# Feed-forward of a three-part block: float32 products in place of split float16 halves

## The chip, the cores and the metric

The kernel runs on one core of a Trainium2 chip. The metric is the device time of one execution in microseconds (us); the median of three runs is 2263.87 us (2255.55 to 2277.88). Its engines work side by side and wait for one another by semaphores: TensorE (PE, with its weight loads as PEld), VectorE (DVE), ScalarE (ACT), GpSimd (POOL), and SyncE (SP), which here only issues DMAs.

## The reference, cut to what matters

The input is 32 sequences of 512 rows of 256 float32 values, 16384 rows in all. It passes through a feed-forward layer of experts, causal attention, and the same feed-forward layer again, each behind a layer norm and added to its input (the feed-forward by half). The change touches the feed-forward alone:

```python
xn = x_flat * rsqrt(mean(x_flat * x_flat) + EPS) * norm_weight   # 16384 rows of 256
probs = softmax(xn @ router_w.T + router_b)                      # 8 experts
gates, idx = top_k(probs.T, T // e)                              # each expert takes 2048 rows
xe = xn[idx]
hmid = gelu(einsum('ech,efh->ecf', xe, fc1_w) + fc1_b)           # 256 -> 1024
ye = einsum('ecf,ehf->ech', hmid, fc2_w) + fc2_b                 # 1024 -> 256
out = zeros.at[flat_idx].add(ye * gates)                         # then over the sum of gates
```

## The kernel before, in words

The program has four stages, parted by barriers (`stage_end`): a scan that normalises all rows and makes the router's logits, feed-forward layer 0, attention, feed-forward layer 1. A feed-forward layer first searches each expert's threshold (`route`), then runs `ffn`: 8 experts with 4 chunks of 512 rows each, 32 chunks a layer, numbered n; E is the expert, c the chunk within it, `E % 2` and `n % 2` pick a buffer of two.

For each chunk GpSimd gathers 512 rows of `z_d` into `xe` by their numbers, gathers the gates' weights, and later scatters the result with an add (12 indirect DMAs a chunk). `z_d` holds rows that are already normalised, but for the norm weight. TensorE multiplies in float16: a float32 value is kept as two float16 halves, high and low, and `split3` makes a product of three matmuls (high x high, high x low, low x high; lines 1314 to 1316). All splits are made by ScalarE (the high half, a scaled copy) and VectorE (the low half, the value less the high one): of the rows (`rows_hi`, `rows_lo`, tile `xs`), of both weight matrices (`w1_hi`, `w1_lo`, `w2_hi`, `w2_lo`, out of the staging tiles `w1_st` and `w2_st`), and of the hidden values (`gelu` writes `hf` and then `hid_h`; `hidden_lo` writes `hid_l`). The first weights take the norm weight with them (`nws`, times 64). SyncE turns the split rows with DMA transposes (`columns`, line 399) into `xt`, the layout in which 256 lies on the partitions.

fc1 of a chunk makes 8 blocks of 128 hidden features by 512 rows, over two halves of the depth of 256: 8 x 2 x 3 = 48 matmuls of 512 columns, into PSUM banks 2, 3 and 7 in turn. fc2 makes 4 blocks of 128 rows by 256 columns over 8 parts of the depth of 1024: 4 x 8 x 3 = 96 matmuls of 256 columns, into banks 4 and 5. The order is written out by hand: in turn m every engine runs a loop over t of 0 to 3, and TensorE does fc1 blocks 2t and 2t+1 of chunk m, then fc2 block t of chunk m-1. In an expert's first two chunks it also does a `pick` for the next expert (4 matmuls of 128 columns, line 1462), which finds that expert's row numbers out of a table `tile_of` that VectorE makes (`tiles`, lines 1092 to 1094). VectorE adds the second bias (`y_bias`, `yb`), ScalarE scales by the gate (`y_out`, `ys`).

The scan stage makes two small matrices in float32 (`attention_weights`, lines 1320 to 1327 of TensorE's program), which the change leaves alone:

```python
for a, c, b in ((0, 1, 4), (2, 3, 5)):
    for m in range(KD):
        for k in range(KD):
            last = pe.matmul(bank(b)[:, m * D:(m + 1) * D], wst[:, a, k, m * P:(m + 1) * P], wst[:, c, k, :],
                             start=(k == 0), stop=(k == KD - 1))
```

Here KD is 2, P 128 and D 256. Its float32 transposes by TensorE stand at line 1357 (scan) and line 1508 (attention, 10 for each of 32 sequences).

## Time and profile before

| | us |
|---|---|
| median of 3 runs | 2263.87 |
| the profiled execution's own time | 2258.29 |
| its span in the trace | 2256.6 |
| feed-forward layer 0, first fc1 to last fc2 | 738.5 |
| feed-forward layer 1, the same | 733.1 |
| granted TensorE clock, mean of the span | 0.931 |

The profile is of one execution. A group of its rows stands for all instructions of one line, engine, operation and shape; "mean ns of one" is a record's length, and the records of TensorE overlap. The idle time beside a group is what the engine waited just before it, with what ended the wait; "issue" means that nothing in the profile did.

### The profile page before, as it was taken

To read this page: it belongs to the slowest core of one execution; us is meant where nothing else is said; L and a number is where in the kernel's file an instruction comes from. 1 tells how busy PE (TensorE), PEld (TensorE's weight loads), DVE (VectorE), ACT (ScalarE), POOL (GpSimd) and SP (SyncE) were. 2 spreads that over 40 slices of the span, in tenths; PEclk is the share of its full clock that TensorE was granted. 3 is DMA by queue.
4 is the path that set the end of the run, shared out by engine and by line. 5 is a ranking of instruction groups with operands and counts; after the bars stand their busy time and mean duration, and the time that the engine had idled before them with its cause. 6 is when DMAs were issued, how large, how long until landed. Compare 5 with 4: busy or idle time off the path is not lost. (4 is left out here: it accounts for less than half of the span.)

```text
span 2256.6 us, 40866 instructions
## 1 busy us (share of the span) xinstructions
PE 1939.7 (86%) x14740; PEld 1337.4 (59%) x14740; DVE 1390.5 (62%) x3900; ACT 1427.6 (63%) x2800; POOL 1224.7 (54%) x1366
## 2 busy tenths in 40 slices
PE   4733899999999999779999999228899999999997
PEld 4631556566666666547777777115565666666665
DVE  6978654555554543358888888787554545455532
ACT  6955556566565665368888887445565666666654
POOL 4302676576766666544444443024766667666665
PEclk9556999999999999989999999659999999999999
DMA  8894354464655443435555553213554645456443
GB/s 288 297 303 137 88 98 92 80 122 80 101 108 92 83 78 64 80 92 153 152 155 153 159 153 104 86 42 102 96 95 87 116 84 98 86 93 106 77 65 47
DMA packets 354059, 259.03 MB, mean 115 GB/s; under 512 B 229440, under 2 KB 333120, under 8 KB 353600
## 3 DMA queue, kind: packets, MB, share of 16 engines
q1 hardware_dynamic: 296512, 189.12, 30.1%
q0 software_dynamic: 57344, 67.29, 19.5%
q8 instruction: 117, 1.92, 0.3%
q14 instruction: 86, 0.70, 0.1%
HBM read 121.03 MB, written 101.71 MB: 99 GB/s over the span
## 5 line engine op out<-in xcount | busy, mean ns | idle before, releaser
L1127 DVE SCALAR_TENSOR_TENSOR hid_l<-hf,hid_h 128x512 f16<-128x512 f32 x512 | 354.8, 697 | 483.6 <-ACT hid_h L635 372.5
L1316 PE MATMUL ps<-w_h,hid_l 128*128 128x256 f16 x2048 | 559.0, 273 | 13.1 <-issue 13.0
L1314 PE MATMUL ps<-w_h,hid_h 128*128 128x256 f16 x2048 | 559.0, 273 | 6.9 <-issue 5.6
L1315 PE MATMUL ps<-w_l,hid_h 128*128 128x256 f16 x2048 | 559.0, 273 | 5.7 <-issue 5.5
L723 ACT ACTIVATE hf<-ps,b 128x512 f32<-128x512 f32 x512 | 344.7, 673 | 170.4 <-remote 106.9
L1314 PE MATMUL ps<-xt,w_h 128*128 128x512 f16 x1024 | 396.9, 388 | 28.3 <-DMA xt<-xs 15.0
L1315 PE MATMUL ps<-xt,w_h 128*128 128x512 f16 x1024 | 396.7, 387 | 4.9 <-issue 4.9
L1316 PE MATMUL ps<-xt,w_l 128*128 128x512 f16 x1024 | 395.9, 387 | 1.4 <-issue 1.2
L550 POOL DMA_INDIRECT xe<-z_d,tok x256 | 269.7, 1054 | 231.7 <-DVE gate_at L1114 152.2
L635 ACT ACTIVATE ys<-yb,weight 128x256 f32<-128x256 f32 x256 | 128.3, 507 | 387.6 <-DVE yb L1145 300.3
L635 ACT ACTIVATE hid_h<-hf 128x512 f16<-128x512 f32 x512 | 322.6, 630 | 16.3
L570 POOL DMA_INDIRECT x_d<-ys,tok x128 | 215.9, 1686 | 162.3 <-ACT ys L635 126.8
L560 POOL DMA_INDIRECT weight<-gate_d,gate_at x256 | 253.5, 990 | 86.6 <-issue 77.5
L570 POOL DMA_INDIRECT out<-ys,tok x128 | 215.9, 1687 | 152.7 <-ACT ys L635 118.7
L1314 PEld LDWEIGHTS ps<-w_h,hid_h 128*128 128x128 f16 x2048 | 200.5, 98 | 67.4 <-issue 12.5
L1315 PEld LDWEIGHTS ps<-w_l,hid_h 128*128 128x128 f16 x2048 | 200.5, 98 | 60.6 <-issue 13.8
L1316 PEld LDWEIGHTS ps<-w_h,hid_l 128*128 128x128 f16 x2048 | 200.5, 98 | 35.6 <-issue 12.7
L1145 DVE TENSOR_TENSOR yb<-ps,b_now 128x256 f32<-128x256 f32 x256 | 107.5, 420 | 165.1 <-remote 123.5
L1314 PEld LDWEIGHTS ps<-xt,w_h 128*128 128x128 f16 x1024 | 102.0, 100 | 137.3 <-issue 27.6
L1316 PEld LDWEIGHTS ps<-xt,w_l 128*128 128x128 f16 x1024 | 101.9, 100 | 132.1 <-issue 17.1
L1315 PEld LDWEIGHTS ps<-xt,w_h 128*128 128x128 f16 x1024 | 101.8, 99 | 98.7 <-issue 11.3
L506 POOL TENSOR_TENSOR nt<-mv,minus_one 128x4 f32<-128x4 f32 (+1 forms) x80 | 16.2, 202 | 241.5 <-DVE mv L903 232.9
(279 smaller groups left out, 3722.0 us busy)
## 6 DMA issues: line engine op xcount, KB each, us to landing
w_st<-fc_t SPq DMA_DIRECT2D x32, 1024.0 KB
xin<-x SPq DMA_DIRECT2D x32, 512.0 KB, 5.3
z_d<-zz SPq DMA_DIRECT2D x32, 512.0 KB, 3.6
xa<-x_d SPq DMA_DIRECT2D x32, 512.0 KB, 4.5
out<-x SPq DMA_DIRECT2D x32, 512.0 KB, 5.2
z_d<-z SPq DMA_DIRECT2D x32, 512.0 KB, 6.1
xe<-z_d,tok POOLq DMA_INDIRECT x256, 3.2
xt<-xs SPq DMA_TRANSPOSE x256
```

Of the source, the lines that this page charges most:

```text
L506: steps.done(pool.tensor_tensor(minus_m, m, minus_one[:, 0:n, :], ALU.mult))
L550: pool.indirect_dma_start(xe[:, n % 2, t, :], None, rows, bass.IndirectOffsetOnAxis(ap=tok[:, E % 3, k:k + 1].bitcast(U32), axis=0)).then_ ...
L560: pool.indirect_dma_start(weight[:, E % 3, k:k + 1], None, gate_d, bass.IndirectOffsetOnAxis(ap=gate_at[:, E % 3, k:k + 1].bitcast(U32), a ...
L570: pool.indirect_dma_start(acc, bass.IndirectOffsetOnAxis(ap=tok[:, E % 3, k:k + 1].bitcast(U32), axis=0), ys[:, n % 2, t, :], None, comput ...
L635: return act.activation(dst, src, ACT.Copy, **kw)
L723: act.activation(hf[:, f % HF, :], bank(FC1[f % 3]), ACT.Gelu, bias=b1[:, e, f:f + 1], scale=1.0 / WS).then_inc(s_gelu, 1)
L1127: dve.scalar_tensor_tensor(hid_l[:, n % 2, f, :], hf[:, f % HF, :], HS, hid_h[:, n % 2, f, :], ALU.mult, ALU.subtract).then_inc(s_hl, 1)
L1145: dve.tensor_tensor(yb[:, n % 2, t, :], bank(4 + t % 2)[:, 0:D], b2_now[:, n // NC % 2], ALU.add).then_inc(s_yb, 1)
L1314: pe.matmul(dst, lh, rh, start=first, stop=False)
L1315: pe.matmul(dst, lh, rl, start=False, stop=False)
L1316: return pe.matmul(dst, ll, rh, start=False, stop=last)
```

## The change

The feed-forward products are made in float32 by single calls of `matmul`, two where there were six for a block of fc1, eight where there were 24 for a block of fc2. The halves, their tiles (`w1_st`, `w2_st`, `b2_st` and the `_h` and `_l` tiles), the scalings by 64 and 16, and all instructions that made them go. Weights are loaded by DMA straight into `w1` and `w2`, each of two float32 buffers for the experts in turn; the second bias too. `rows_lo`, `hidden_lo`, `w1_lo`, `w2_lo` and `b2_rows` are gone from VectorE's program, and `ginv` is scaled by 0.5 alone. Rows are turned by TensorE: 8 float32 transposes a chunk of `xe` into PSUM bank 1 (bank 4 for half of a layer's first chunk), from which ScalarE (half 0) and VectorE (half 1) copy them to `xt`, multiplied by the norm weight. `gelu` writes the float32 tile `hid` that fc2 reads.

```diff
-        xs = sb("xs", [P, TG, 2, D], F16, shared)
-        xt = sb("xt", [P, 2, 2, KD, S], F16, shared)
-        hf = sb("hf", [P, HF, S], F32, shared)
-        hid_h = sb("hid_h", [P, 2, KF, S], F16, shared)
-        hid_l = sb("hid_l", [P, 2, KF, S], F16, shared)
+        xt = sb("xt", [P, 2, KD, S], F32, shared)
+        hid = sb("hid", [P, 2, KF, S], F32, shared)
...
                 def w1_in(E):
-                    wait(sp, s_w1, KD * E)
-                    sp.dma_start(w1_st[:, :, :], fc1_t[E - E0].rearrange("(k p) f -> p k f", p=P)).then_inc(s_w1d, 16)
+                    wait(sp, s_h, KF * NC * (E - 1))
+                    sp.dma_start(w1[:, E % 2], fc1_t[E - E0].rearrange("(k p) f -> p k f", p=P)).then_inc(s_w1d[E % 2], 16)
 
                 def w2_in(E):
-                    wait(sp, s_w2, 4 * E)
-                    wait(sp, s_b2, E)
-                    sp.dma_start(w2_st[:, :, :], fc2_t[E - E0].rearrange("(k p) d -> p k d", p=P)).then_inc(s_w2d, 16)
-                    sp.dma_start(b2_st[:, :], fc2_b[E - E0].rearrange("(a d) -> a d", a=1).broadcast_to([P, D])).then_inc(s_b2d, 16)
-
-                def columns(n):
-                    wait(sp, s_h, KF * (n - 1))
-                    for t in range(TG):
-                        sp.wait_ge(s_xsl, TG * n + t + 1)
-                        sp.dma_start_transpose(xt[:, n % 2, :, :, t * P:(t + 1) * P].rearrange("p h k s -> p (h k) s"),
-                                               xs[:, t].rearrange("p h d -> p (h d)")).then_inc(s_xt[n % 2], 16)
...
+                w2_in(E0 + 1)
                 sp.wait_ge(s_gate, layer + 1)
                 sp.dma_start(gate_d.rearrange("(e t p) a -> t e (p a)", e=NE, p=P), gate[:, :, :]).then_inc(s_gate_d, 16)
-                w2_in(E0 + 1)
-                for m in range(1, LAST):
-                    n, ahead = N0 + m, (N0 + m) // NC + 2
-                    if 3 <= m + 1 < LAST:
-                        columns(n + 1)
-                    if ahead < E0 + NE:
-                        if n % NC == 2:
-                            w1_in(ahead)
-                        if n % NC == 3:
-                            w2_in(ahead)
+                for E in range(E0 + 2, E0 + NE):
+                    w1_in(E)
+                    w2_in(E)
...
-                    wait(pool, s_xsl, TG * (n - 1))
+                    wait(pool, s_xp, KD * (n - 1))
...
-                def rows_hi(n):
-                    if n > N0:
-                        act.wait_ge(s_xe[n % 2], landed_rows(n))
-                    wait(act, s_xt[(n - 1) % 2], 16 * TG * ((n - 1) // 2 + 1) if n > 0 else 0)
-                    for t in range(TG):
-                        if n == N0:
-                            act.wait_ge(s_first[t], 16 * (layer + 1))
-                        copy(xs[:, t, 0, :], xe[:, n % 2, t, :]).then_inc(s_xsh, 1)
+                def columns(n):
+                    act.wait_ge(s_xp, KD * n + (2 if n == N0 else 1))
+                    wait(act, s_h, KF * (n - 1))
+                    copy(xt[:, n % 2, 0, :], bank(1), scale=nw[:, 0:1]).then_inc(s_xta, 1)
 
                 def gelu(n, f):
                     e = n // NC - E0
                     if f == 0:
                         wait(act, s_y, TG * (n - 1))
                     act.wait_ge(s_h, KF * n + f + 1)
-                    wait(act, s_hl, KF * n + f - (HF - 1))
-                    act.activation(hf[:, f % HF, :], bank(FC1[f % 3]), ACT.Gelu, bias=b1[:, e, f:f + 1],
-                                   scale=1.0 / WS).then_inc(s_gelu, 1)
-                    act.wait_ge(s_gelu, KF * n + f + 1)
-                    copy(hid_h[:, n % 2, f, :], hf[:, f % HF, :], scale=HS).then_inc(s_hh, 1)
-
-                def w1_hi(E, k):
-                    if k == 0:
-                        act.wait_ge(s_w1d, 16 * (E + 1))
-                        wait(act, s_h, KF * NC * (E - 1))
-                    copy(w1_h[:, E % 2, k, :], w1_st[:, k, :], scale=nws[:, k:k + 1]).then_inc(s_w1h, 1)
-
-                def w2_hi(E, h):
-                    if h == 0:
-                        act.wait_ge(s_w2d, 16 * (E + 1))
-                        wait(act, s_y, TG * NC * (E - 1))
-                    part = slice(h * KF // 4, (h + 1) * KF // 4)
-                    copy(w2_h[:, E % 2, part, :], w2_st[:, part, :], scale=WS).then_inc(s_w2h, 1)
+                    act.activation(hid[:, n % 2, f, :], bank(FC1[f % 3]), ACT.Gelu, bias=b1[:, e, f:f + 1]).then_inc(s_gelu, 1)
...
-                        if t == 0 and m + 1 < LAST:
-                            rows_hi(n + 1)
-                        if ahead < E0 + NE:
-                            if c == 1 and t % 2 == 1:
-                                w1_hi(ahead, t // 2)
-                            if c == 2:
-                                w2_hi(ahead, t)
+                        if t == 1 and m + 1 < LAST:
+                            columns(n + 1)
...
+                def columns(n):
+                    dve.wait_ge(s_xp, KD * (n + 1))
+                    wait(dve, s_h, KF * (n - 1))
+                    dve.tensor_scalar(xt[:, n % 2, 1, :], bank(4 if n == N0 else 1), nw[:, 1:2], None, ALU.mult).then_inc(s_xtd, 1)
 
                 def y_bias(n, t):
                     dve.wait_ge(s_y, TG * n + t + 1)
                     wait(dve, s_ys, TG * (n - 2) + t + 1)
                     if n % NC == 0 and t == 0:
-                        dve.wait_ge(s_b2, n // NC + 1)
+                        dve.wait_ge(s_b2d[n // NC % 2], 16 * (n // NC // 2 + 1))
                     dve.tensor_tensor(yb[:, n % 2, t, :], bank(4 + t % 2)[:, 0:D], b2_now[:, n // NC % 2], ALU.add).then_inc(s_yb, 1)
...
-                for h in range(4):
-                    w2_lo(E0, h)
                 for m in range(LAST + 1):
                     n = N0 + m
                     ahead, c = n // NC + 1, n % NC
                     if more and c == 0 and m > 0:
                         tiles(ahead - E0, ahead)
                     for t in range(TG):
-                        if m < LAST:
-                            hidden_lo(n, 2 * t)
-                            hidden_lo(n, 2 * t + 1)
                         if m >= 1:
                             y_bias(n - 1, t)
-                        if t == 0 and m + 1 < LAST:
-                            rows_lo(n + 1)
+                        if t == 2 and m + 1 < LAST:
+                            columns(n + 1)
                         if m < NC:
                             first_turns(m, t)
-                        if more:
-                            if m >= NC and c < 2 and t % 2 == 1:
-                                count_slots(ahead - E0, ahead, 2 * c + t // 2)
-                            if c == 2 and t < 2:
-                                w1_lo(ahead, t)
-                            if c == 2 and t == 3:
-                                b2_rows(ahead)
-                            if c == 3:
-                                w2_lo(ahead, t)
+                        if more and m >= NC and c < 2 and t % 2 == 1:
+                            count_slots(ahead - E0, ahead, 2 * c + t // 2)
...
+                def turn_block(n, k, t):
+                    return pe.transpose(bank(4 if n == N0 and k == 1 else 1)[:, t * P:(t + 1) * P], xe[:, n % 2, t, k * P:(k + 1) * P], ident[:, :])
+
+                def first_columns():
+
+                    for t in range(TG):
+                        pe.wait_ge(s_first[t], 16 * (layer + 1))
+                        for k in range(KD):
+                            last = turn_block(N0, k, t)
+                    last.then_inc(s_xp, KD)
+
+                def columns(n, k):
+                    if k == 0:
+                        pe.wait_ge(s_xe[n % 2], landed_rows(n))
+                        pe.wait_ge(s_xta, n)
+                        pe.wait_ge(s_xtd, n)
+                    else:
+                        pe.wait_ge(s_xta, n + 1)
+                    for t in range(TG):
+                        last = turn_block(n, k, t)
+                    last.then_inc(s_xp, 1)
+
                 def fc1(n, f):
                     E = n // NC
                     if f == 0:
-                        pe.wait_ge(s_xt[n % 2], 16 * TG * (n // 2 + 1))
+                        pe.wait_ge(s_xta, n + 1)
+                        pe.wait_ge(s_xtd, n + 1)
                         if n % NC == 0:
-                            pe.wait_ge(s_w1, KD * (E + 1))
+                            pe.wait_ge(s_w1d[E % 2], 16 * (E // 2 + 1))
                     wait(pe, s_gelu, KF * n + (f - 2 if f > 2 else (-1, 0, -2)[f]))
                     for k in range(KD):
-                        last = split3(bank(FC1[f % 3]), (w1_h[:, E % 2, k, f * P:(f + 1) * P], w1_l[:, E % 2, k, f * P:(f + 1) * P]),
-                                      (xt[:, n % 2, 0, k, :], xt[:, n % 2, 1, k, :]), k == 0, k == KD - 1)
+                        last = pe.matmul(bank(FC1[f % 3]), w1[:, E % 2, k, f * P:(f + 1) * P], xt[:, n % 2, k, :],
+                                         start=(k == 0), stop=(k == KD - 1))
                     last.then_inc(s_h, 1)
 
                 def fc2(n, t):
                     E = n // NC
                     if t == 0:
-                        pe.wait_ge(s_hl, KF * (n + 1))
+                        pe.wait_ge(s_gelu, KF * (n + 1))
                         if n % NC == 0:
-                            pe.wait_ge(s_w2, 4 * (E + 1))
+                            pe.wait_ge(s_w2d[E % 2], 16 * (E // 2 + 1))
                     wait(pe, s_yb, TG * n + t - 1)
-                    dst = bank(4 + t % 2)[:, 0:D]
                     for f in range(KF):
-                        cols = slice(t * P, (t + 1) * P)
-                        last = split3(dst, (hid_h[:, n % 2, f, cols], hid_l[:, n % 2, f, cols]), (w2_h[:, E % 2, f, :], w2_l[:, E % 2, f, :]),
-                                      f == 0, f == KF - 1)
+                        last = pe.matmul(bank(4 + t % 2)[:, 0:D], hid[:, n % 2, f, t * P:(t + 1) * P], w2[:, E % 2, f, :],
+                                         start=(f == 0), stop=(f == KF - 1))
                     last.then_inc(s_y, 1)
 
                 def pick(E, q):
                         last = pe.matmul(bank(6)[:, j * P:(j + 1) * P], tile_of[:, k * P:(k + 1) * P], counts[:, E % NE, :], start=True, stop=True)
                     last.then_inc(s_pick, 1)
 
-                for q in range(3):
+                for q in range(2):
                     pick(E0, q)
+                first_columns()
+                pick(E0, 2)
                 for m in range(LAST + 1):
                     n = N0 + m
                     ahead, c = n // NC + 1, n % NC
                             fc1(n, 2 * t + 1)
                         if m >= 1:
                             fc2(n - 1, t)
+                        if 1 <= t <= 2 and m + 1 < LAST:
+                            columns(n + 1, t - 1)
                         if NC <= m and ahead < E0 + NE and c < 2 and t % 2 == 0:
                             pick(ahead, 2 * c + t // 2)
                         if (m, t) == (0, 3):

```

On TensorE, in the middle of an expert's chunk, before, the last two rows of an fc2 block and the first four of the twelve fc1 rows behind it (`w_h` and `w_l` are the weights' halves):

```order
L1315 MATMUL ps<-w_l,hid_h 128x256
L1316 MATMUL ps<-w_h,hid_l 128x256
L1314 MATMUL ps<-xt,w_h 128x512
L1315 MATMUL ps<-xt,w_h 128x512
L1316 MATMUL ps<-xt,w_l 128x512
L1314 MATMUL ps<-xt,w_h 128x512
```

and now the whole of a chunk's turn, with fc1 at line 1366, fc2 at 1378, transposes at 1336:

```order
L1366 MATMUL ps<-xt,w 128x512 x4
L1378 MATMUL ps<-w,hid 128x256 x8
L1366 MATMUL ps<-xt,w 128x512 x4
L1378 MATMUL ps<-w,hid 128x256 x8
L1336 MATMUL ps<-ident,xe 128x128 x4
L1366 MATMUL ps<-xt,w 128x512 x4
L1378 MATMUL ps<-w,hid 128x256 x8
L1336 MATMUL ps<-ident,xe 128x128 x4
L1366 MATMUL ps<-xt,w 128x512 x4
L1378 MATMUL ps<-w,hid 128x256 x8
```

The twelve matmuls of two fc1 blocks and the 24 of an fc2 block became 4 and 8 calls, and two groups of four transposes of the next chunk stand behind the second and third fc2 block.

On VectorE, where the next expert's table is made at an expert's first chunk, before:

```order
L1150 SCALAR_TENSOR_TENSOR w_l<-w_st,w_h 128x512
L1127 SCALAR_TENSOR_TENSOR hid_l<-hf,hid_h 128x512 x2
L1145 TENSOR_TENSOR yb<-ps,b_now 128x256
L1150 SCALAR_TENSOR_TENSOR w_l<-w_st,w_h 128x512
L1092 TENSOR_SCALAR tile_of<-slot_row,first 128x2048
L1093 TENSOR_SCALAR below<-slot_row,last_of 128x2048
L1094 TENSOR_TENSOR tile_of<-tile_of,below 128x2048
```

and now:

```order
L1071 TENSOR_TENSOR yb<-ps,b_now 128x256 x4
L1064 TENSOR_SCALAR xt<-ps,nw 128x512
L1071 TENSOR_TENSOR yb<-ps,b_now 128x256
L1033 TENSOR_SCALAR tile_of<-slot_row,first 128x2048
L1034 TENSOR_SCALAR below<-slot_row,last_of 128x2048
L1035 TENSOR_TENSOR tile_of<-tile_of,below 128x2048
```

The low halves of the hidden values and of the weights no longer stand ahead of the table; a bias add does, and a copy of turned rows two steps earlier.

## Rows read from the trace of the kernel before

**Rows 1.** The page, part 1: busy us, share of the span, instructions of each engine.
```profile
PE 1939.7 (86%) x14740; PEld 1337.4 (59%) x14740; DVE 1390.5 (62%) x3900; ACT 1427.6 (63%) x2800; POOL 1224.7 (54%) x1366
```

**Rows 2.** Busy time by stage: window, length, busy us (instructions), granted clock, DMA share, GB/s.
```profile
207.20:945.70 738.50, 697.83 (x4730) 457.45 (x4730) 383.30 (x921) 444.03 (x805) 474.26 (x381) 0.98 0.49 89
...
1512.10:2245.20 733.10, 695.68 (x4730) 457.35 (x4730) 382.14 (x920) 444.63 (x805) 473.33 (x380) 0.98 0.49 90
2245.20:2256.60 11.40, 0.04 (x1) 0.00 (x0) 0.42 (x1) 0.51 (x1) 2.90 (x2) 0.62 0.19 23
```

**Rows 3.** Groups of TensorE by form: count, busy us, mean ns, idle before.
```profile
L1315 PE MATMUL ps<-w_l,hid_h 128*128 128x256 f16 x2048 | 559.0, 273 | 5.7 <-issue 5.5
...
L1315 PE MATMUL ps<-xt,w_h 128*128 128x512 f16 x1024 | 396.7, 387 | 4.9 <-issue 4.9
...
L1508 PE MATMUL ps<-ident,pr 128*128 128x128 f32 x320 | 45.9, 274 | 1.5 <-ACT pr L810 1.3
...
L1462 PE MATMUL ps<-counts,tile_of 128*128 128x128 f16 x256 | 26.9, 230 | 46.7 <-DVE tile_of L1094 42.2 <-DVE tok_f L1105 3.1 <-issue 1.4
```

**Rows 4.** TensorE in order of time: start us, us, what.
```profile
700.52 0.27 PE L1314 MATMUL ps<-w_h,hid_h 128*128 128x256 f16 x1
...
703.14 0.39 PE L1462 MATMUL ps<-counts,tile_of 128*128 128x128 f16 x4
703.36 0.38 PE L1314 MATMUL ps<-xt,w_h 128*128 128x512 f16 x1
...
705.95 0.27 PE L1314 MATMUL ps<-w_h,hid_h 128*128 128x256 f16 x1
```

**Rows 5.** What TensorE waited for, 207.2 to 945.7: us in total, times, longest.
```profile
PE ps L1462 <- DVE tile_of L1094: 12.8, 7, 3.9
PE ps L1316 <- issue: 8.1, 14, 1.1
PE ps L1314 <- ACT hf L723: 7.8, 12, 1.9
```

**Rows 6.** Line 1326, float32 products: ns min/median/max, first and last start.
```profile
L1326 PEld LDWEIGHTS ps<-wst x16: 190/335/337, 32.3 to 37.3; 128*128 128x128 f32 x16
L1326 PE MATMUL ps<-wst x16: 379/590/774, 32.3 to 37.5; 128*128 128x256 f32 x16
```

**Rows 7.** TensorE in order of time, 37 to 38 us.
```profile
36.69 1.24 PE L1326 MATMUL ps<-wst 128*128 128x256 f32 x5
```

**Rows 8.** TensorE in order of time, 1004.5 to 1005.7 us.
```profile
1004.65 0.93 PE L1508 MATMUL ps<-ident,pr 128*128 128x128 f32 x7
```

**Rows 9.** Weight loads of TensorE by form, one of the six groups.
```profile
L1316 PEld LDWEIGHTS ps<-w_h,hid_l 128*128 128x128 f16 x2048 | 200.5, 98 | 35.6 <-issue 12.7
```

**Rows 10.** Groups of ScalarE, VectorE and GpSimd by form.
```profile
L723 ACT ACTIVATE hf<-ps,b 128x512 f32<-128x512 f32 x512 | 344.7, 673 | 170.4 <-remote 106.9 <-PE ps L1316 54.3 <-issue 6.9
...
L635 ACT ACTIVATE ys<-yb,weight 128x256 f32<-128x256 f32 x256 | 128.3, 507 | 387.6 <-DVE yb L1145 300.3 <-issue 87.3
...
L1094 DVE TENSOR_TENSOR tile_of<-tile_of,below 128x2048 f16<-128x2048 f16 x14 | 17.2, 1231 | 1.5
...
L550 POOL DMA_INDIRECT xe<-z_d,tok x256 | 269.7, 1054 | 231.7 <-DVE gate_at L1114 152.2 <-issue 79.5
L560 POOL DMA_INDIRECT weight<-gate_d,gate_at x256 | 253.5, 990 | 86.6 <-issue 77.5 <-DMA gate_d<-gate 9.1
L570 POOL DMA_INDIRECT out<-ys,tok x128 | 215.9, 1687 | 152.7 <-ACT ys L635 118.7 <-issue 34.1
```

**Rows 11.** Busy time of all engines in two us of a stall.
```profile
415.00:417.00 2.00, 1.03 (x5) 0.35 (x5) 0.00 (x0) 0.00 (x0) 0.94 (x1) 1.00 0.02 0
```

**Rows 12.** All engines in order of time at the start of the first layer.
```profile
129.54 45.82 SPq L393 DMA_DIRECT2D b_st<-fc_b  x1
...
203.03 0.42 ACT L635 ACTIVATE xs<-xe 128x256 f16<-128x256 f32 x1 [1.44 <-DMA xe<-z_d,tok]
...
207.23 0.61 PE L1314 MATMUL ps<-xt,w_h 128*128 128x512 f16 x1 [7.06 <-DMA xt<-xs]
```

69 lines of the change are left out of this document (16 added, 53 removed).

## The prediction

> **What bounds the kernel now.** I read the page's busy shares first, then the same engines by stage, then TensorE's groups, then single rows for the distance from one matmul to the next. The page says that TensorE is busy 86% of the span and that nothing else is above 63% [rows 1]. By stage the two feed-forward layers take 738.5 and 733.1 us of the 2256.6, with TensorE busy for 94 and 95% of them at a granted clock of 0.98; no other engine passes 65% there [rows 2]. Nearly all of that is the six groups of half products: 48 matmuls of 512 columns and 96 of 256 for each chunk of 512 rows, 64 chunks in all (two of the six groups stand in [rows 3], the others have the same counts and, within 1 ns, the same means).
>
> The mean of 387 or 273 ns in those groups is no price, since each record ends long after the next begins. The starts give the price: 24 matmuls of 256 columns from 700.52 to 703.14, 0.109 us each; four picks to 703.36, 0.055 each; 12 matmuls of 512 columns from there to 705.95, 0.216 each [rows 4]. A chunk so costs 48 x 0.216 + 96 x 0.109 + 4 x 0.055 = 21.0 us, and 32 of them 674 us. The layers last 65 and 59 us more. In the first, TensorE waited 12.8 us for the tile_of table and 7.8 for the gelu [rows 5]. That leaves about 45: a clock of 0.98 is 4% of 738 us at the half level, some 13 us lost; "issue" before one of the three products alone is 8.1 [rows 5]; the rest are gaps that lie under the recorded tails. So TensorE's own rate is the bound, and the change must be priced in its matmuls.
>
> **What a float32 product costs.** The change has 16 float32 calls of 512 columns and 32 of 256 for each chunk where 48 and 96 float16 calls stood: a third. The kernel already has float32 products, those of line 1326, with fc2's exact shape: 128x128 stationary, 256 moving columns. Two things are to be seen in their rows. First, the loops there make 8 calls (two products, two row blocks, two halves of the depth), and the trace holds 16 matmuls and 16 weight loads [rows 6]: each float32 call becomes two. A float32 transpose does not: the 320 calls of line 1508 are 320 rows [rows 3]. Second, their distance. The last five start at 36.69 and end 1.24 us later [rows 7]; the shortest record is 379 ns, so four distances make 0.86 us, 0.215 each. I take 0.216, about twice the float16 price of that width. The median record is 590 ns, 211 more than the shortest [rows 6]: there the distance was doubled, as at the half level of the clock. A call of 256 columns is then 2 x 0.216 = 0.432 us against 3 x 0.109 = 0.327 now: four passes for three.
>
> For 512 columns no float32 product exists. Bounds: twice the float16 distance is 0.432; the float16 pair says that 256 more columns cost 0.107 a pass, and with two passes 0.216 + 0.214 = 0.430. I take 0.430.
>
> - fc1: 16 x 2 x 0.430 = 13.8 us a chunk (10.4 now).
> - fc2: 32 x 2 x 0.216 = 13.8 us (10.5 now).
> - New on TensorE: 8 transposes of xe. Seven of line 1508 last 0.93 us with tails of 0.27 [rows 3, 8], so 0.110 each: 0.9 us.
> - Picks: unchanged, 0.2 us.
>
> Together 28.7 us against 21.0; 32 chunks are 918 us against 674. **This is +244 us a layer before anything is taken back.**
>
> A weight load counts too. In fc2 one precedes each matmul. In float16 it lasts 98 ns under a matmul of 109 [rows 9]; in float32 190 at the shortest [rows 6], and it must hide under 216. In line 1326 it does: 0.215 is the distance with a load in between. The Trainium skill, "TensorE: Matmul & The Clock Gate", section on weight-path perf modes, says that fast weight load is off for FP32. By that rule the trace agrees (190 against 98 ns); with loads and matmuls in a row the sum would be the third rival's, and the distance of 0.215 speaks for overlap.
>
> **What is given back.** The splitting work leaves ScalarE and VectorE. It lay beside TensorE's, so by itself it is worth nothing; ScalarE's chunk becomes 8 gelus of 0.67, 4 scalings of 0.51 and one copy as long as a gelu, 8.1 us of 28.7 [rows 10]. What it held up returns. The wait for tile_of comes since VectorE starts that table behind the last hid_l and the split of w2; now only a bias add stands ahead, the table's three operations take at most 3 x 1.23 us [rows 10], and the pick is reached after fc1, fc1 and fc2, 6.9 us into the chunk. The waits for the gelu go: a bank is asked for again 1.7 us later at the earliest, and a gelu takes 0.67. The DMA transposes leave SyncE's queue, so a chunk's columns no longer wait for a landing.
>
> What remains is "issue" and the half-level stretches behind it. In one of them, 415 to 417 us, TensorE stalls within one accumulation, VectorE and ScalarE do nothing, and the DMA share is 0.02 [rows 11]: it isn't one engine's lateness, and I can't say whether fewer instructions or the missing transposes end it. Bounds: 0, and the 45 us a layer left above. I take 12, nearer to the lower end, since such gaps sit between matmuls, of which there are now two thirds, each covering twice the time.
>
> The start of a layer: the fourth part of the first chunk's rows is on hand at 203.03 (ScalarE's copy) and the first fc1 starts at 207.23, behind the subtraction and a DMA transpose [rows 12]. Now two transposes of 0.2 (half clock) and one copy of 0.7 lie there: fc1 at about 204.5, 2.7 us gained a layer. A layer's end, 11.4 us after the last fc2 [rows 2], is as it was. The first expert's weights are as before: the last of their transfers is issued by 175.4 [rows 12], 29 us before fc1. The next expert's are now asked for right behind them and needed over a hundred us later; all others have four chunks, 115 us. GpSimd needs 4 x (1.05 + 0.99 + 1.69) = 14.9 us a chunk and 12 gaps of 0.3 (79.5 us over 254) [rows 10], 18.5 of 28.7. New waits are two: TensorE's second block of transposes waits until ScalarE has emptied bank 1, 6.9 us after the first; and VectorE's copy waits for them with a bias add behind it, which TensorE asks for 6.9 us later. Both cost nothing with that room; without it, each would cost a copy, 0.7 us a chunk or 45 us in all.
>
> **Sum**, against the profiled execution's 2258.3 us: 2258.3 - 738.5 - 733.1 + 2 x (918 + 12) - 2 x 2.7 = 2641 us. The median of the runs is 2263.9, 5.6 above the profiled one, within their spread; the forecast is for either.
>
> **Rivals.**
> - *A float32 call costs half rate in all, not twice that.* Then a call is one matmul of 0.216 or 0.430 us, TensorE's chunk is 6.9 + 6.9 + 1.1 = 14.9 us, and GpSimd's 18.5 us becomes the bound: 781 us outside the layers + 2 x 592 = about 1970 us, **faster**. It decides as soon as a call of 256 columns costs under 0.327 us. For it: each row is just twice the float16 distance. Against it: 16 rows for 8 calls. 3%. The Trainium skill, "Perfetto Trace Analysis", section Engine Utilization, divides the array's peak by 2 for FP32_LOW_HIGH; read for the whole product it gives this rival, and the count of rows says that it holds for each of two.
> - *Float32 work doesn't hold the clock.* At the half level all along a layer is 2 x 918, and the whole 4450 us. Against it: the records of line 1326 shrink to 379 ns within the group itself [rows 6, 7], so the clock rose on float32 products. 2%.
> - *Weight loads come out from under fc2.* Over 216 ns a load sets the pace; at 240 ns it costs 4096 x 24 ns = 98 us, with no overlap at all 6144 x 190 ns = 1167 us (3808 us). Against it: 0.215 in line 1326. 2%.
> - *The stalls stay whole*: 45 us a layer for 12, 2707 us. The range holds it.
>
> **The numbers.** Forecast 92%, rivals 3, 2 and 2, and 1 for a change that comes to nothing. Stalls of 0 to 45 us a layer give 2617 to 2707; with 5 us for the runs' spread the range is 2612 to 2712. 1% of 2264 is 23 us, about what a measurement tells from none; faster 0.03, same 0.01, slower 0.96.
>
> **What the profile will show.** 2048 fc1 and 4096 fc2 float32 matmul rows, with starts 0.430 and 0.216 us apart; two layers of about 930 us with TensorE busy 97% or more; no wait for tile_of or gelu; weight loads near 190 ns; ScalarE and VectorE under a third busy there. One row per call, or loads over 216 ns, would prove me wrong, as would a granted clock under 0.95 in the layers.

## The result and the profile after

| | before | changed |
|---|---|---|
| median of 10 runs each | 2263.66 us (2255.55 to 2277.88) | 2628.87 us (2625.09 to 2631.44) |
| ratio, 95% interval | | 1.161 (1.1584 to 1.1636) |
| profiled execution: own time, span | 2258.3, 2256.6 us | 2629.67, 2627.9 us |

The changed kernel is 365 us slower by the medians, and 371 by the two profiled executions that the rows below come from. The forecast was 2641 in a range of 2612 to 2712.

The page of the changed kernel, part 1 (busy us, share of the span, instructions), for [rows 1]:

```profile
PE 2396.4 (91%) x12180; PEld 1657.9 (63%) x12180; DVE 927.5 (35%) x3084; ACT 1041.8 (40%) x2000; POOL 1165.7 (44%) x1366
```

VectorE and ScalarE lost 463 and 386 us of work, and TensorE gained 457. By stage, for [rows 2] (window, length, busy us with instructions of PE, PEld, DVE, ACT, POOL, then granted clock, DMA share, GB/s):

```profile
0.00:203.60 203.60, 95.39 (x1130) 83.51 (x1131) 160.54 (x555) 133.64 (x270) 54.46 (x147) 0.66 0.79 280
203.60:1129.00 925.40, 921.80 (x3442) 616.02 (x3442) 157.70 (x531) 256.89 (x414) 449.41 (x382) 1.00 0.26 51
1129.00:1690.05 561.05, 456.40 (x4167) 342.02 (x4167) 451.31 (x1468) 393.86 (x901) 210.24 (x457) 0.90 0.45 131
1690.05:2616.80 926.75, 922.63 (x3442) 616.38 (x3442) 157.55 (x531) 256.89 (x414) 449.45 (x382) 1.00 0.25 51
2616.80:2627.90 11.10, 0.13 (x1) 0.00 (x0) 0.42 (x1) 0.51 (x1) 2.15 (x2) 0.66 0.20 24
```

The two layers went from 738.5 and 733.1 us to 925.4 and 926.75, 380.5 more; the rest of the kernel gave back 9.2. TensorE is busy 99.6% of the layers, ScalarE 28%, VectorE 17%, and the clock is at 1.00.

TensorE's groups (line, shapes, count, busy us and mean ns of one, idle before and its releaser), for [rows 3, 9]. The count of fc1 (L1366) and fc2 (L1378) is twice that of the calls (1024 and 2048), L1336 are the transposes, and the weight load is 190 ns where float16 had 98:

```profile
L1366 PE MATMUL ps<-xt,w 128*128 128x512 f32 x2048 | 931.4, 598 | 1.8 <-issue 0.9 <-DVE xt L1064 0.8
L1378 PE MATMUL ps<-w,hid 128*128 128x256 f32 x4096 | 926.0, 379 | 4.8 <-issue 4.8
...
L1336 PE MATMUL ps<-ident,xe 128*128 128x128 f32 x512 | 79.9, 278 | 5.6 <-DMA xe<-z_d,tok 5.6
```

```profile
L1378 PEld LDWEIGHTS ps<-w,hid 128*128 128x128 f32 x4096 | 778.3, 190 | 217.6 <-issue 124.9
```

The price comes from the starts again. TensorE in order of time (start, us, what), for [rows 4]:

```profile
599.80 1.46 PE L1378 MATMUL ps<-w,hid 128*128 128x256 f32 x6
601.09 3.60 PE L1366 MATMUL ps<-xt,w 128*128 128x512 f32 x8
604.53 1.67 PE L1378 MATMUL ps<-w,hid 128*128 128x256 f32 x7
```

Six rows of 256 columns take 1.29 us, 0.215 each; eight of 512 take 3.44, 0.430 each. Both are the prices of the forecast.

What TensorE waited for in the first layer (us in total, times, longest), for [rows 5]:

```profile
PE ps L1378 <- issue: 2.3, 4, 1.0
PE ps L1387 <- DVE tile_of L1035: 1.0, 1, 1.0
PE ps L1366 <- issue: 0.5, 1, 0.5
PE ps L1366 <- DVE xt L1064: 0.2, 1, 0.2
```

12.8 us for tile_of have become 1.0, and no gelu is waited for. At the start of the layer, for [rows 12], ScalarE and VectorE copy side by side and fc1's rows begin at 203.6, 3.6 us earlier than before:

```profile
202.05 0.69 PE L1336 MATMUL ps<-ident,xe 128*128 128x128 f32 x2 [0.47 <-DMA xe<-z_d,tok]
...
202.77 0.69 ACT L607 ACTIVATE xt<-ps,nw 128x512 f32<-128x512 f32 x1 [16.02 <-PE ps L1336]
202.77 0.75 DVE L1064 TENSOR_SCALAR xt<-ps,nw 128x512 f32<-128x512 f32 x1 [3.73 <-PE ps L1336]
...
203.63 1.19 PE L1366 MATMUL ps<-xt,w 128*128 128x512 f32 x1 [0.46 <-issue]
```

One stall is left in each layer. For [rows 11], the same columns as by stage:

```profile
278.00:282.50 4.50, 2.16 (x9) 1.23 (x7) 0.35 (x2) 0.18 (x1) 0.96 (x2) 0.96 0.01 0
282.50:286.00 3.50, 3.27 (x6) 1.36 (x5) 2.60 (x14) 2.67 (x6) 0.00 (x0) 0.56 0.00 0
```

ScalarE and VectorE at the end of it, and GpSimd, which had begun at 259.55 to issue sixteen indirect DMAs, the last one here:

```profile
278.32 0.94 POOL L532 DMA_INDIRECT weight<-gate_d,gate_at  x1 [0.30 <-issue]
...
282.15 0.42 DVE L1071 TENSOR_TENSOR yb<-ps,b_now 128x256 f32<-128x256 f32 x1 [15.28 <-remote]
282.32 1.26 ACT L690 ACTIVATE hid<-ps,b 128x512 f32<-128x512 f32 x2 [12.93 <-remote]
```

VectorE's bias add at 282.15 needs an fc2 block whose rows had ended by 272.1, and ScalarE's first gelu at 282.32 an fc1 block that had ended by 274.6. Both engines were idle for over 12 us, though what they needed had been done for 8 to 10. They started 3 us after GpSimd's last DMA.

The trace also records when a semaphore was raised (some records are missing, these five are there), and this shows on which side the delay lies. TensorE had five signals to give between 272.1 and 276.3: an fc2 block, a group of transposes, a pick and two fc1 blocks. Their updates are recorded at 282.12, 282.18, 282.24, 282.30 and 282.36, in that order and 0.06 us apart; over the two layers the median of this lag is 0.015 us. So the signals were raised late; the other engines didn't read them late. TensorE itself went on until 278.6 and then nearly stood still, with these five outstanding. The forecast couldn't explain such stalls, and half of the experiments are about them.

### The profile page after: what moved, and what is told of

Read it like the earlier page. It is cut to its first block and busy times, and to the rows that moved or that the text cites. A ratio compares the mean times of both kernels' runs of the same rounds, so it can differ in the third digit from the quotient of the medians.

```text
span 2627.9 us, 33471 instructions
## 1 busy us (share of the span) xinstructions
PE 2396.4 (91%) x12180; PEld 1657.9 (63%) x12180; DVE 927.5 (35%) x3084; ACT 1041.8 (40%) x2000; POOL 1165.7 (44%) x1366
## 5 line engine op out<-in xcount | busy, mean ns | idle before, releaser
L1366 PE MATMUL ps<-xt,w 128*128 128x512 f32 x2048 | 931.4, 598 | 1.8 <-issue 0.9
L1378 PE MATMUL ps<-w,hid 128*128 128x256 f32 x4096 | 926.0, 379 | 4.8 <-issue 4.8
L1378 PEld LDWEIGHTS ps<-w,hid 128*128 128x128 f32 x4096 | 778.3, 190 | 217.6 <-issue 124.9
L1366 PEld LDWEIGHTS ps<-xt,w 128*128 128x128 f32 x2048 | 379.2, 192 | 380.6 <-issue 375.8
L690 ACT ACTIVATE hid<-ps,b 128x512 f32<-128x512 f32 x512 | 351.5, 687 | 586.4 <-PE ps L1366 495.4
L481 POOL TENSOR_TENSOR zs<-nt,minus_half 128x4 f32<-128x4 f32 (+1 forms) x80 | 91.0, 1138 | 6.3
L1218 PE MATMUL ps<-v_h,pt_h 128*128 128x264 f16 x320 | 88.4, 276 | 2.4 <-DVE pt_l L1144 2.4
L1219 PE MATMUL ps<-v_l,pt_h 128*128 128x264 f16 x320 | 88.3, 276 | 0.0
L1220 PE MATMUL ps<-v_h,pt_l 128*128 128x264 f16 x320 | 88.3, 276 | 0.0
L1336 PE MATMUL ps<-ident,xe 128*128 128x128 f32 x512 | 79.9, 278 | 5.6 <-DMA xe<-z_d,tok 5.6
L1336 PEld LDWEIGHTS ps<-ident,xe 128*128 128x128 f32 x512 | 64.4, 143 | 22.7 <-DMA xe<-z_d,tok 8.5
L1261 PE MATMUL ps<-ident,zz 128*128 128x128 f32 x256 | 55.8, 391 | 24.3 <-ACT zz L633 24.3
```

The source lines that it names most:

```text
L481: steps.link(pool.tensor_tensor(zs[:, zat:zat + n, :], c, minus_half[:, 0:n, :], ALU.pow))
L690: act.activation(hid[:, n % 2, f, :], bank(FC1[f % 3]), ACT.Gelu, bias=b1[:, e, f:f + 1]).then_inc(s_gelu, 1)
L1218: pe.matmul(dst, lh, rh, start=first, stop=False)
L1219: pe.matmul(dst, lh, rl, start=False, stop=False)
L1336: return pe.transpose(bank(4 if n == N0 and k == 1 else 1)[:, t * P:(t + 1) * P], xe[:, n % 2, t, k * P:(k + 1) * P], ident[:, :])
L1366: last = pe.matmul(bank(FC1[f % 3]), w1[:, E % 2, k, f * P:(f + 1) * P], xt[:, n % 2, k, :], start=(k == 0), stop=(k == KD - 1))
```

## Experiments

The first four are on the price of TensorE's work, the others on the stalls. Of the stalls three theories stood: **A**, the DMA transposes bring them; **B**, the number of TensorE's instructions; **C**, signals from TensorE reach the other engines late while GpSimd issues indirect DMAs with hardly a pause. Edits are against the changed kernel unless said otherwise, and are shortened to the lines that matter.

Ratios are to the median of the kernel before that was taken beside each group of experiments: 2271.57 us for 1 to 4, 2293.84 for 5 to 8, 2288.7 for 9 and 10, 2270.41 for 11 and 12. That median moves by 1%; the changed kernel's hardly does (2628.87, and 2629.91 in experiment 11). So variants of the changed kernel are compared by the length of their layers, or by their medians, and not by these ratios alone.

**1. The float16 halves kept, rows turned by TensorE** (edit of the kernel before: the transposes of the changed kernel, and ScalarE and VectorE split the columns out of PSUM into halves).

```diff
-    sp.dma_start_transpose(xt[:, n % 2, :, :, t * P:(t + 1) * P]..., xs[:, t]...)
+    pe.transpose(bank(1)[:, t * P:(t + 1) * P], xe[:, n % 2, t, k * P:(k + 1) * P], ident[:, :])
+    copy(xt[:, n % 2, 0, k, :], bank(1)...).then_inc(s_xsh, 1)
+    dve.tensor_tensor(xt[:, n % 2, 1, k, :], bank(1)..., xt[:, n % 2, 0, k, :], ALU.subtract)...
```

> Float16 halves as before, but the rows are turned by TensorE (8 float32 transposes a chunk) and split out of PSUM; no DMA transposes. Theory A (the stalls of about 45 us a layer in the kernel before come with the DMA transposes): TensorE's chunk is 21.0 + 0.9 = 21.9 us, a layer 702 us plus 8 to 20 of waits, the whole 2200 to 2235 us, faster than both kernels. Theory B (the stalls come with the number of instructions or with GpSimd's gathers, the transposes have no part): the stalls stay and the turns are added, 28 us a layer: 2290 to 2315 us.

Measured 2272.32 us, ratio to before 1.000 (0.9981 to 1.0019). Its two layers:

```profile
211.70:955.30 743.60, 718.57 (x4978) 484.25 (x4978) 383.52 (x872) 441.37 (x743) 469.82 (x380) 0.99 0.34 65
1522.90:2265.70 742.80, 716.29 (x4978) 483.11 (x4978) 383.23 (x872) 441.85 (x743) 469.69 (x380) 0.99 0.34 65
```

A miss for both expectations. The turns (the transposes of a chunk's rows) cost 8 x 0.109 us a chunk, so 32 chunks are 700 us of TensorE's work instead of 674; the time lost above that fell from 65 and 59 us to 43. The move of the transposes alone is worth nothing in sum: what it saves pays for its own TensorE time. The 365 us belong to the rest of the change, the float32 products and the splits that went with them.

**2. Each turn issued twice.**

```diff
                     for t in range(TG):
+                        turn_block(n, k, t)
                         last = turn_block(n, k, t)
```

> The changed kernel with every transpose of xe but the first chunk's made twice, into the same place. If a transpose costs its distance on TensorE and nothing hides it: 62 chunks x 8 x 0.109 = +54 us, 2683 us. If the transposes lie in time that TensorE would have waited anyway, under +10 us: 2629 to 2639.

Measured 2686.72 us, ratio 1.1825 (1.1785 to 1.1866). Layers 952.0 and 951.0 us, 26.6 and 24.3 over the changed kernel. 31 chunks of 8 x 0.109 are 27: next to nothing hides TensorE's work, and the transposes' term of the forecast was right.

**3. The DMA transposes put back beside the float32 work**, on spare tiles, four a chunk on SyncE's queue.

```diff
+    sp.dma_start_transpose(spare_t[:, n % 2, :, :, t * P:(t + 1) * P]..., spare[:, t]...).then_inc(s_spare, 16)
```

> The changed kernel with four DMA transposes a chunk of a spare float16 tile added on SyncE's queue, as many as before the change made; their result is used by nothing. Theory A (DMA transposes cause the stalls): stalls come back, 20 to 45 us a layer less what the lighter TensorE queue absorbs, 2660 to 2720 us. Theory B (they don't): 2629 us within 8.

Measured 2637.25 us, ratio 1.1607 (1.1567 to 1.1647), the same ratio as the changed kernel, and 8 us more by the medians. The DMA share rose from 0.26 to 0.38, and the layers are 928.2 and 927.05, 2.8 and 0.3 us longer:

```profile
205.70:1133.90 928.20, 923.14 (x3442) 617.05 (x3442) 157.99 (x531) 256.97 (x414) 449.72 (x382) 0.99 0.38 68
```

The expectation of theory A was 20 to 45 us a layer, and in this kernel it falls. In the kernel before, the transposes can still have had a part in the loss: there experiment 1 took them away, and 16 to 21 us a layer of it went.

**4. fc1 over half its depth**: one call a block instead of two.

```diff
-    for k in range(KD):
-        last = pe.matmul(bank(FC1[f % 3]), w1[:, E % 2, k, ...], xt[:, n % 2, k, :], start=(k == 0), stop=(k == KD - 1))
+    last = pe.matmul(bank(FC1[f % 3]), w1[:, E % 2, 0, ...], xt[:, n % 2, 0, :], start=True, stop=True)
```

> The changed kernel with fc1 over the first 128 of its 256 depth only (8 float32 calls of 512 columns a chunk for 16; the rest of the sum is left out). If two passes of 0.429 us each are the price of a call and TensorE is the only bound: 64 x 8 x 2 x 0.429 = -439 us, 2190 us. If a call costs half of that in TensorE time (one instruction's worth), -220 us: 2409. If another engine binds below 28.7 us a chunk, less than -439.

Measured 2211.98 us, ratio 0.9732 (0.9698 to 0.9766).

```profile
205.60:922.20 716.60, 704.93 (x2930) 520.15 (x2930) 160.25 (x531) 250.27 (x414) 450.56 (x382) 0.99 0.35 66
```

This kernel leaves out half of fc1's sum. The layer lost 208.8 us, of the 220 that 8 calls x 2 x 0.430 x 32 are. Had a call been one pass, only 110 could have gone. The other 11 us are in part new waits, 6.7 us for a gelu and 3.4 more for tile_of; with shorter chunks GpSimd's DMAs, 17.7 us a chunk by their records in the changed kernel, fill more of each.

**5. Both products over half their depth**, which makes each cost what the first rival gave a full one. Half of both sums is left out.

```diff
+    last = pe.matmul(bank(FC1[f % 3]), w1[:, E % 2, 0, ...], xt[:, n % 2, 0, :], start=True, stop=True)
-    for f in range(KF):
+    for f in range(KF // 2):
```

> The changed kernel with half the depth left out of both products: 8 fc1 and 16 fc2 float32 calls a chunk for 16 and 32. That is the TensorE time of the rival in which a call costs half. If TensorE stays the bound at 6.9 + 6.9 + 1.1 = 14.9 us a chunk: 2629 - 64 x 13.8 = 1746 us. If GpSimd binds, with 4 gathers, 4 gate gathers and 4 scatters of 0.98, 0.95 and 1.58 us and 12 gaps of 0.3, 17.7 us a chunk: about 1925 to 1970 us.

Measured 1948.72 us; the kernel before took 2293.84 beside it, ratio 0.8489 (0.8465 to 0.8514).

```profile
204.20:782.60 578.40, 507.11 (x1906) 329.83 (x1906) 155.59 (x531) 242.35 (x414) 445.95 (x378) 0.96 0.41 80
```

What was waited for (the whole kernel):

```profile
ACT ys L607 <- DMA weight<-gate_d,gate_at: 320.4, 52, 8.0
...
PE ps L1365 <- ACT hid L690: 109.9, 53, 11.1
```

A chunk takes 18.1 us with 14.9 of TensorE's work: ScalarE waits for the gates that GpSimd hasn't fetched yet. GpSimd's 445.95 us of work in the layer and a gap of 0.30 us at each of its 378 instructions make 559 of the 578.4. The bound is GpSimd, as that rival had it, at 18.5 and 1970 us.

**6. fc2 in calls of 128 columns**, so 8192 rows with a weight load each.

```diff
+    for half in (slice(0, P), slice(P, D)):
+        for f in range(KF):
+            last = pe.matmul(bank(4 + t % 2)[:, half], hid[...], w2[:, E % 2, f, half], start=(f == 0), stop=(f == KF - 1))
```

> The changed kernel with fc2 in calls of 128 columns, 64 a chunk for 32: the same columns under twice the weight loads, a load before each matmul of 0.109 us. If the load's recorded 190 ns sets the pace once it is longer than its matmul: 128 x 0.190 = 24.3 us for 13.8 a chunk, +672 us, 3300. If a load is only recorded so long and its true pace is like that of the float32 transposes (loads recorded with 141 ns at a distance of 0.109): +10 to +30 us, 2640 to 2660.

Measured 2683.6 us, ratio 1.1691 (1.1658 to 1.1723). Loads and matmuls of that line (ns min/median/max), and TensorE in order of time:

```profile
L1379 PEld LDWEIGHTS ps<-w,hid x8192: 186/192/333, 225.3 to 2671.2; 128*128 128x128 f32 x200
L1379 PE MATMUL ps<-w,hid x8192: 269/275/572, 225.7 to 2671.3; 128*128 128x128 f32 x200
```

```profile
601.68 3.73 PE L1379 MATMUL ps<-w,hid 128*128 128x128 f32 x32
605.25 0.60 PE L1336 MATMUL ps<-ident,xe 128*128 128x128 f32 x4
```

32 rows in 3.57 us are 0.112 each, under loads whose records say 192 ns. The recorded length of a load is therefore not the pace at which loads can follow each other, and the third rival ("over 216 ns a load sets the pace") had its threshold in the wrong quantity. 128 rows of 0.112 against 64 of 0.216 cost 0.5 us a chunk, 33 us; the median is 55 above the changed kernel's, over the 30 of the expectation. The layers are 952.7 and 953.2:

```profile
204.80:1157.50 952.70, 940.75 (x5490) 690.67 (x5490) 157.90 (x531) 258.39 (x414) 448.98 (x382) 0.99 0.26 50
```

TensorE's rows account for some 934 us of each, so about 19 are lost where the changed kernel lost 7 and 9, with GpSimd's work the same (448.98 against 449.41 us). This bears on theory B, see the table below. The Trainium skill, "TensorE: Matmul & The Clock Gate", section "The mechanism", says in its list of what overlaps that weight loads do so with matmuls in flight only when their row groups differ. The trace disagrees with that line: each load here is of all 128 rows, as each matmul is, and it lies under them. The same section also says that a load which targets the background weight buffer is pulled ahead; the trace fits that, and doesn't name the buffer.

**7. GpSimd filled**: six gathers more a chunk, of gates into a spare tile, from the second expert of a layer on.

```diff
+    for t in range(6):
+        k = TG * c + t % TG
+        pool.indirect_dma_start(spare[:, t // TG, t % TG:t % TG + 1], None, gate_d,
+                                bass.IndirectOffsetOnAxis(ap=gate_at[:, E % 3, k:k + 1].bitcast(U32), axis=0)).then_inc(s_spare, 16)
```

> The changed kernel with six more gathers of gates for each chunk, from the second expert of a layer on, into a spare tile: GpSimd issues for 25.2 of 28.7 us a chunk for 17.7. DMA transposes alone brought no stalls. Theory C (the stalls of the kernel before come where GpSimd issues indirect DMAs with hardly a pause, 18.5 of 21 us a chunk): stalls return, 15 to 45 us a layer, 2660 to 2715 us. Rival (the number of TensorE's instructions or the splitting's waits cause them): 2629 us within 10.

Measured 2716.63 us, ratio 1.184 (1.1813 to 1.1867). The layer, fc1's group, and rows of a chunk:

```profile
203.60:1170.70 967.10, 931.72 (x3442) 614.30 (x3442) 156.74 (x531) 250.09 (x414) 611.37 (x550) 0.99 0.26 49
```

```profile
L1378 PE MATMUL ps<-xt,w 128*128 128x512 f32 x2048 | 935.3, 600 | 56.3 <-ACT hid L700 53.5 <-DVE xt L1076 1.8 <-issue 0.9
```

```profile
600.94 0.94 POOL L534 DMA_INDIRECT weight<-gate_d,gate_at  x1 [0.30 <-issue]
...
603.59 0.69 ACT L700 ACTIVATE hid<-ps,b 128x512 f32<-128x512 f32 x1 [0.61 <-issue]
604.68 0.94 POOL L541 DMA_INDIRECT spare<-gate_d,gate_at  x1 [0.30 <-issue]
605.10 1.67 PE L1390 MATMUL ps<-w,hid 128*128 128x256 f32 x7
605.93 0.94 POOL L541 DMA_INDIRECT spare<-gate_d,gate_at  x1 [0.30 <-issue]
605.98 0.69 ACT L700 ACTIVATE hid<-ps,b 128x512 f32<-128x512 f32 x1 [1.70 <-PE ps L1378]
```

41.7 us came back in the first layer and 41.4 in the second, with the same TensorE instructions and the same DMA share of 0.26. ScalarE's second gelu starts 0.88 us behind the first fc2 row (605.98 against 605.10); in a chunk of the changed kernel it was 0.20 (261.38 against 261.18). TensorE now waits for gelus, 53.5 us in all. The semaphore records show the same as in the stall above: five signals of TensorE, due from 608.7 to 612.9, stand at 614.49 to 614.73, 0.06 us apart, 2.6 us behind the end of a run of GpSimd's DMAs. Theory C has its main support here. B alone can't be the cause, since TensorE's instructions didn't change (and experiment 1 had more of them than the kernel before, with less time lost); experiment 6 shows that their number has a part.

**8. GpSimd lightened in the kernel before**: gates fetched for a layer's first three experts alone; the others are scaled by old gates.

```diff
-                    if m < LAST:
+                    if m < 3 * NC:
                         weights(N0 + m)
```

> The kernel before with the gates gathered for the first three experts of a layer only (later experts are scaled by stale gates): GpSimd issues 13.5 of 21 us a chunk for 18.5. Theory C: the stalls go, 20 to 40 us a layer, 2185 to 2225 us. Rival: nothing, 2264 us within 10.

Measured 2219.02 us, ratio 0.9663 (0.9625 to 0.9701).

```profile
207.30:926.00 718.70, 692.33 (x4730) 459.98 (x4730) 386.23 (x921) 447.81 (x805) 389.81 (x301) 0.98 0.51 91
```

The layers lost 19.8 and 18.7 us against [rows 2] (the profiled spans differ by 41, the medians taken side by side by 75). TensorE's, ScalarE's and VectorE's instructions are the same ones; 80 small DMAs a layer fewer on GpSimd did it.

**9 and 10. The table tile_of made earlier**, in the kernel before and in that of experiment 1.

```diff
-                    if more and c == 0 and m > 0:
-                        tiles(ahead - E0, ahead)
+                    if m == NC:
+                        tiles(2, E0 + 2)
...
+                        if m > NC and c == 2 and t == 2 and ahead + 1 < E0 + NE:
+                            tiles(ahead + 1 - E0, ahead + 1)
```

> The kernel before, with VectorE's table tile_of (L1094) for the next expert made in the third chunk of the expert before, after its last pick, and no longer just ahead of the first pick that reads it. Six of seven tables a layer are moved; the first two of a layer can't be. Theory (what TensorE waits for there comes back whole): the profile of the kernel before has 12.8 and 15.0 us of waits for tile_of in the two layers, 27.8 us; some 4 us of each are the first tables of the layer and stay, so about 20 us come back: 2244 against 2264, ratio 0.991. Rival (TensorE's pace is set by what follows it, so that the wait returns as another one, for the gelu or as issue): less than 7 us, ratio over 0.997. In the profile the first theory wants waits for tile_of under 10 us in the two layers and layers of about 728 and 723 us.

> The float16 halves with rows turned by TensorE (the kernel of the first experiment, 2272), with the same earlier tables of tile_of. Its waits for tile_of were 30.0 us in all. Theory (the wait comes back whole): 20 to 24 us less than 2272, about 2250, ratio to the kernel before 0.99; the layers, 743 each, become 732. Rival (the gain is eaten by other waits): over 2265, ratio over 0.997.

Measured 2279.38 us with before at 2288.7 beside it, ratio 0.9958 (0.9935 to 0.9981), and 2297.9 us, ratio 1.0049 (1.0023 to 1.0074). TensorE's waits in experiment 9, first layer:

```profile
PE ps L1316 <- ACT hf L723: 11.8, 15, 2.0
...
PE ps L1464 <- DVE tile_of L1094: 4.8, 2, 3.9
```

and in the second:

```profile
PE ps L1464 <- DVE tile_of L1094: 13.6, 4, 5.2
PE ps L1316 <- ACT hf L723: 10.5, 13, 2.0
```

The waits for tile_of fell by 9 us of the 20 expected, and those for the gelu rose by 10, from 12.2, so that TensorE's waits came to the same sum. The layers weren't the 728 and 723 us expected, but longer than in [rows 2]:

```profile
206.30:952.60 746.30, 703.68 (x4730) 457.45 (x4730) 383.85 (x921) 445.55 (x805) 478.01 (x381) 0.97 0.48 88
1519.30:2258.00 738.70, 702.66 (x4728) 458.83 (x4729) 383.11 (x920) 445.81 (x805) 477.44 (x379) 0.97 0.48 89
```

The median is 9 us below the one beside it, 0.4%, which neither the waits nor the layers explain; too little to build on, and the theory that the wait comes back whole has failed. In experiment 10 the waits for tile_of fell by 7 us and those for the gelu rose by 10 (13.9 us in experiment 1, 23.5 here), and the kernel was no faster. That the gain is eaten by another wait was the rival in both expectations; why the gelus come later isn't shown.

**11 and 12. One pause in GpSimd's run of sixteen**, at the start of each layer, in the changed kernel and in the one before.

```diff
                 for m in range(2, LAST + 1):
+                    if m == 2:
+                        pool.wait_ge(s_h, KF * N0 + 22)
                     if m + 2 < LAST:
                         gather(N0 + m + 2)
```

> The changed kernel with one wait more on GpSimd: ahead of its third group of gathers in a layer (the one that begins at 269.58 us and is the ninth of sixteen indirect DMAs issued back to back) it waits until TensorE has signalled 22 fc1 blocks, at about 276 us. Nothing else moves; the rows that this group fetches are wanted at about 293 us. Theory C (signals of TensorE arrive late while GpSimd issues indirect DMAs without a pause): ScalarE's gelu of the block that ends at 274 and VectorE's bias add of the block that ends at 272 start within 1 us of those ends and no longer at 282.3 and 282.15; the stall of some 5 us at 278 to 286 us goes, and its twin in the second layer: layers of 920 to 922 us for 925.4 and 926.75, span about 2618, ratio to before about 4 thousandths under that of the changed kernel. Rival (the stall has another cause, such as the place in the program or the weights of the next expert): the same stall at the same place, or one of the same size 6 us later, layers of 925 to 931.

> The kernel before with the same kind of wait: GpSimd waits once a layer, ahead of its third group of gathers (267.3 us, the ninth of sixteen indirect DMAs back to back), until TensorE has signalled 24 fc1 blocks, about 270 us. Theory C: ScalarE's and VectorE's waits of up to 11.4 and 7.8 us for a remote signal between 250 and 320 us shrink, TensorE loses some 5 us less in each layer there: 2254 against 2264, ratio 0.995 to 0.998. Rival (other cause): ratio 1.000 to 1.003, since the gathers only come later. In the rest of the layer GpSimd issues 18.5 of every 23 us in one piece as before, so the 45 us a layer of lost time cannot go by this one wait.

Experiment 11 took 2629.91 us, ratio 1.1577 (1.1542 to 1.1613), and tests nothing: 22 blocks had ended by 269.6, so the wait never held. Its ninth DMA came 0.30 us behind the eighth, and the stall stood where it was (VectorE's late bias add at 280.23, ScalarE's late gelu at 283.16):

```profile
270.51 0.95 POOL L522 DMA_INDIRECT xe<-z_d,tok  x1 [0.30 <-issue]
...
279.26 0.94 POOL L532 DMA_INDIRECT weight<-gate_d,gate_at  x1 [0.30 <-issue]
```

In experiment 12 (24 blocks) it held for 2.4 us:

```profile
267.44 0.95 POOL L560 DMA_INDIRECT weight<-gate_d,gate_at  x1 [0.30 <-issue]
270.80 1.40 POOL L550 DMA_INDIRECT xe<-z_d,tok  x1 [2.41 <-issue]
```

```profile
ACT hf L725 <- remote: 8.0, 3, 6.4
```

Between 250 and 320 us ScalarE's idle time put down to a remote signal is 8.0 us, where the kernel before has 26.7 with a longest of 11.4. By the distances of TensorE's starts, stalls of 5.5 us at 271 to 279 and 6.6 at 296 to 306 have become 4.6 at 282 to 290 and 4.7 at 318 to 325. In the time it can't be told from nothing: 2266.56 us, ratio 0.9991 (0.997 to 1.0012), between the ranges of the two expectations. The pause moved the stalls and shrank them a little, which fits theory C and doesn't show it; shorter runs of DMAs all through the layer weren't tried.

**The late starts counted.** The table takes the 256 bias adds of VectorE in each kernel. Late is one that starts over 1 us after both its fc2 block and VectorE's own work have ended. The blocks are parted by whether they ended while GpSimd issued an indirect DMA (or within 0.35 us behind one, which covers the gap of 0.30 in a run), or in a pause of GpSimd.

| kernel | ended while GpSimd issued: blocks, late | ended in a pause: blocks, late | late in sum, us |
|---|---|---|---|
| before | 226, 45 | 30, 0 | 120 |
| changed | 132, 4 | 124, 0 | 23 |
| experiment 1 | 230, 20 | 26, 0 | 47 |
| experiment 6 (more matmuls) | 129, 22 | 127, 1 | 48 |
| experiment 7 (GpSimd filled) | 190, 60 | 66, 1 | 253 |
| experiment 8 (GpSimd lightened) | 155, 19 | 101, 0 | 69 |

Of 474 blocks that ended in a pause 2 were taken up late, of the 1062 others 170. So the issuing is part of the condition. It isn't all of it: experiment 6 leaves GpSimd as it is in the changed kernel and only doubles fc2's matmuls and loads, and the late starts rise from 4 to 23.

## Why the prediction was right, point by point

- **Four passes for three**: right. 2048 and 4096 rows at 0.430 and 0.215 us; experiment 4 priced fc1's calls by their absence (208.8 us for half of them) and experiment 2 the turns. So a float32 product costs four times a float16 one (0.430 against 0.109 us at 256 columns) and four thirds of the three. The Trainium skill, "Perfetto Trace Analysis", section "Engine Utilization", halves the array's rate for FP32_LOW_HIGH: the trace agrees if this is read of each of the two instructions (0.215 against 0.109 us), and not of the product.
- **The splits off ScalarE and VectorE**: 386 and 463 us of work went, and the layers still follow TensorE's count, so nothing speaks against "worth nothing by themselves"; no run takes the splits away alone.
- **tile_of and gelu given back**: right, to 1.0 and 0 us in each layer.
- **Stalls of 12 us a layer**: a little high. 925.4 and 926.75 less 918 are 7.4 and 8.75 us, with 1.0 of it tile_of and about 5 the one stall. This term was a choice between 0 and 45 without a mechanism, and that it came within 5 us was in part luck. Its reason, fewer matmuls, has some support in experiment 6; the other half, GpSimd's longer pauses, it didn't have.
- **Start and surroundings**: 5.4 us forecast, 9.2 measured: 3.6 at the first layer's start, 5.35 between the layers (the second's own start among it) and 0.3 at the end. The last rows of the first chunk were on hand at 202.05, where the forecast took 203.03 from the kernel before; behind them two transposes and a copy took the 1.5 us that it gave them.
- **Sum**: 2258.3 - 1471.6 + 1852.15 - 9.2 = 2629.7 us, the profiled execution's own time. The forecast was 11 high: 8 in the stalls, 4 around the layers.
- **Rivals**: the half-rate call fell to the count of rows, but its 1970 us was well priced (1949). The clock held at 1.00. The weight loads stayed hidden, and its threshold was wrong, see experiment 6. Stalls whole would have been 2707; the changed kernel lost them for a reason that the forecast left open.
- **That reason**: GpSimd's DMAs take 17.7 us of a chunk of 28.7 now, and took 18.5 of 21 to 23. That the issuing delays TensorE's signals is supported by experiments 7 and 8, which add and take such DMAs and little else, by the count of late starts in the table, and by the semaphore records. That TensorE's number of instructions has a part is supported by experiment 6. How the two work together is open. Experiment 7 also issues more DMAs in number, and a kernel with the same number spread evenly wasn't run.
- **Still open**: the kernel before took 2264 to 2294 us in median from one group of runs to the next, the changed one 2629 and 2630 in two of them. Whether the spread of the former is in its stalls wasn't measured.

## What to carry to other kernels

Before trading float16 halves for float32 products, count matmul rows per call in the trace and take the distance between starts: on this chip three half products cost 0.327 us and the float32 one 0.430 for 256 columns, so, as an estimate from these two, it costs no time only where TensorE has about a quarter of its time to spare. Work taken off engines beside the bound returns at most what the bound waited for: here 849 us of other engines' work went, and TensorE's lost time fell by some 110 us, part of which are the stalls, for 488 us more of its work. And look at how long the engine that issues indirect DMAs goes without a pause, even when nobody seems to wait for it: a block that ended in its pauses was almost never taken up late.

## What the runs showed of the hardware that was not expected

- While GpSimd issued indirect DMAs back to back (0.94 us and a gap of 0.30 each), TensorE's semaphore updates came up to 10 us late, then several at once 0.06 us apart; six more such DMAs a chunk made the layers 41 us longer in a kernel that had lost 8. Of blocks that ended in GpSimd's pauses, 2 of 474 were taken up late, of the others 170 of 1062.
- Float32 weight loads whose records last 192 ns followed each other every 112 ns.
- A float32 transpose is one row of 0.109 us, a float32 product of the same 128 columns two of 0.112.
